# Layer-0 rows interleaved for single loads, and a copy on ACT in place of a second load

## The chip, the core and the metric

The kernel runs on one core of a Trainium2 chip. The metric is the device time of one execution in microseconds. The engines are PE (matrix), DVE (vector), ACT (scalar), POOL (GpSimd) and SP, which here issues nearly all the DMA.

## What is computed

A recommendation tower: 39 embedding rows per sample are gathered, three layers of a compressed interaction network follow, and then a small MLP. The interaction layers are nearly all the work:

```python
x0 = xk = inputs                                  # (1024, 39, 16) as drawn from the tables
for idx, (W, b) in enumerate(params):             # W: 39x39x128, 39x64x128, 39x64x128
    z = einsum('bhd,bkd,hks->bsd', x0, xk, W) + b[None, :, None]
    z = relu(z)
    if idx != 2:
        xk = z[:, :64, :]
        direct.append(z[:, 64:, :])
    else:
        direct.append(z)
logit = sum(concatenate(direct, axis=1), axis=-1)  # then the MLP on [logit, dense_ctx]
```

## The kernel before

The batch of 1024 is cut into 32 steps (`STEPS`) of 32 samples; a step has 32 x 16 = 512 columns (`N`). For each step POOL gathers the embeddings, SP stores them field by field into a scratch in HBM (`x0_dram`, one row of 2 KB per field, the first fields repeated behind the last), and two tiles are loaded back from there.

**Layer 0** uses `x0_shift` and `x0_rep`. Because the products of two fields are symmetric, 20 shifts (`SHIFTS`) cover all pairs. A tile has three slots (`SLOTS`) of 39 partitions, seven tiles (`TILES0`) cover the shifts: slot j, field f holds the rows f + 7j + t in tile t. `load_shifts` (lines 239 to 248) loads each slot by one DMA of 39 rows of 14 KB (12 KB in the last slot, which has six tiles) and a 39-row `x0_rep` beside it: six DMAs. There is one buffer; the loads for step k+1 wait until PE has finished layer 0 of step k (`s_used0`). POOL multiplies (`products0`, line 309), DVE does it for the first two steps (line 558), PE accumulates (line 327).

**Layers 1 and 2** share `x0_pair`: 20 tiles of two fields each, every field broadcast to a block of partitions. Partitions 32 to 95 hold the first field of a pair; 0 to 31 and 96 to 127 both hold the second. `pair_loads` (line 196) makes three DMAs of a part (four tiles; the last part has three and a single field, four DMAs); a step has five parts. `x0_pair` has an even and an odd buffer; part p of step k is loaded once DVE has formed the products of layer 2 of step k-2 for that part (line 252). DVE multiplies a whole part by the layer's input (`products`, line 570, 128 x 2048). Of each layer's ten groups of two tiles five are split: ACT rounds the product (`round_high`, lines 451 and 453), DVE subtracts to get the low part (`low_parts`, lines 582 and 585) and PE multiplies both (lines 358, 359, 363).

**Order by hand.** Each engine runs its program in order. In iteration k (2 to 31) PE does layer 0 of step k, layer 2 of step k-2, layer 1 of step k. DVE does the five parts of layer 2 of step k-2 and then of layer 1 of step k; within a part the product comes first and then the low parts of the part before. ACT does, in turn, the roundings of layer 2 with `relu_next(0, k)` after part 2, then `relu_next(1, k-1)`, then the roundings of layer 1. PE may not start layer 1 of step k before `relu_next(1, k-1)` has read the accumulator (`s_d[1]`). SP issues the store of step k+1, parts 0 and 1 of step k, the layer-0 loads of step k+1, and parts 2 to 4 of step k (lines 268 to 276), all in one queue.

Of the kernel before, what the change touches and what calls it, by code (L numbers as in the profile page):

```python
# [11 lines left out]
B, F, D, S = 1024, 39, 16, 128  # L12
HALF = S // 2
SB = 32
N = SB * D
STEPS = B // SB
# [3 lines left out]
SHIFTS = (F + 1) // 2  # L20
SLOTS = S // F
ROWS0 = SLOTS * F
TILES0 = -(-SHIFTS // SLOTS)
LAST0 = (SHIFTS - SLOTS * (TILES0 - 1)) * F
ROWS_X = F + SHIFTS - 1

# [13 lines left out]
RING = 8  # L42
HRING = 4


GPS = -(-SB // SLOTS)
EB = 4
# [6 lines left out]
MN = 512  # L54
CHUNK = 128
CHUNKS = B // CHUNK


def rows0(t):
    return LAST0 if t == TILES0 - 1 else ROWS0  # L60

# [22 lines left out]
def build(nc, dense, ids, base, table, w0a, w0b, wp, ws, wtail, biases, wt1, bt1, wt2, bt2, wt3, ident, out):  # L86
# [84 lines left out]
    s_scr = [sem(f"x0_stored_{e}") for e in range(EB)]  # L171
    s_shift = sem("shifts_loaded")
    s_pair = [[sem(f"pairs_loaded_{p}_{part}") for part in range(PARTS)] for p in ("even", "odd")]
    s_prod0, s_used0 = sem("layer0_products_ready"), sem("layer0_products_used")
    s_prod, s_used = sem("products_ready"), sem("products_used")
    s_hi, s_lo = sem("high_ready"), sem("low_ready")
# [19 lines left out]
    def pair_loads(i, part):  # L196
        t0 = PT * part
        tiles = min(PT, TILES - 1 - t0)
        x = x0_pair[:, i % 2, :, :]

        def rows(field, partitions, n):
            at = x0_dram[i, field, :]
            return bass.AP(at.tensor, at.offset, [[0, partitions], [1, n * N]])

        loads = [(x[QUAD:3 * QUAD, t0:t0 + tiles, :], rows(t0, 2 * QUAD, tiles)),
                 (x[0:QUAD, t0:t0 + tiles, :], rows(TILES + t0, QUAD, tiles)),
                 (x[3 * QUAD:S, t0:t0 + tiles, :], rows(TILES + t0, QUAD, tiles))]
        if tiles < PT:
            loads.append((x[0:HALF, TILES - 1, :], rows(TILES - 1, HALF, 1)))
        return loads  # L210

    def pairs_loaded(i, part):
        return s_pair[i % 2][part], 16 * (4 if part == PARTS - 1 else 3) * (i // 2 + 1)

    block = nc.Block()
    with block:

        @block.sync
        def _(sp):
            sp.dma_start(idx[:, :], ids).then_inc(s_ids, 16)  # L220
            sp.dma_start(idx_base[:, :], base).then_inc(s_ids, 16)
            sp.dma_start(w_0[:, :, :], w0a).then_inc(s_w0, 16)
            sp.dma_start(stage_0, w0b).then_inc(s_w0, 16)
            for l in range(2):
                sp.dma_start(stage_s[:, l, :, :], ws[l]).then_inc(s_wraw, 16)
                sp.dma_start(stage_t[:, l, :], wtail[l]).then_inc(s_wraw, 16)
            for l in range(2):
                sp.dma_start(w_p[:, l, :, :], wp[l]).then_inc(s_wp, 16)

            def store(i):  # L230
                sp.wait_ge(*emb_ready(i))
                for j in range(SLOTS):
                    cols = GPS * D if j < SLOTS - 1 else (SB - GPS * (SLOTS - 1)) * D
                    at = slice(j * GPS * D, j * GPS * D + cols)
                    sp.dma_start(x0_dram[i, 0:F, at], emb[j * F:(j + 1) * F, i % EB, 0:cols]).then_inc(s_scr[i % EB], 16)  # L235
                    sp.dma_start(x0_dram[i, F:ROWS_X, at],
                                 emb[j * F:j * F + ROWS_X - F, i % EB, 0:cols]).then_inc(s_scr[i % EB], 16)

            def load_shifts(i):
                sp.wait_ge(*stored(i))  # L240
                if i > 0:
                    sp.wait_ge(s_used0, i)
                for j in range(SLOTS):
                    tiles = min(TILES0, SHIFTS - j * TILES0)
                    at = x0_dram[i, j * TILES0, :]
                    sp.dma_start(x0_shift[j * F:(j + 1) * F, 0:tiles, :],  # L246
                                 bass.AP(at.tensor, at.offset, [[N, F], [1, tiles * N]])).then_inc(s_shift, 16)
                    sp.dma_start(x0_rep[j * F:(j + 1) * F, :], x0_dram[i, 0:F, :]).then_inc(s_shift, 16)  # L248

            def load_pairs(i, part):  # L250
                if i >= 2:
                    sp.wait_ge(s_prod, first_group(2, i - 2) + PG * (part + 1))
                for to, of in pair_loads(i, part):
                    sp.dma_start(to, of).then_inc(s_pair[i % 2][part], 16)  # L254

            store(0)
            load_shifts(0)
            sp.wait_ge(s_pad, 1)
            for part in range(PARTS):
                load_pairs(0, part)  # L260
            sp.dma_start(eye[:, :], ident).then_inc(s_eye, 16)
            store(1)
            load_shifts(1)
            for part in range(PARTS):
                load_pairs(1, part)
            store(2)
            load_shifts(2)
            for k in range(2, STEPS):
                if k + 1 < STEPS:
                    store(k + 1)  # L270
                load_pairs(k, 0)
                load_pairs(k, 1)
                if k + 1 < STEPS:
                    load_shifts(k + 1)
                for part in range(2, PARTS):
                    load_pairs(k, part)

            sp.wait_ge(s_mz, 1)
            for at in DENSE_AT:
                sp.dma_start(dense_in[:, :, at:at + DENSE], dense.rearrange("(c p) f -> p c f", p=CHUNK)).then_inc(s_dense, 16)  # L280
            sp.dma_start(w_t1[:, 0:2, :], wt1[0:2 * S, :].rearrange("(k p) j -> p k j", p=S)).then_inc(s_wt, 16)
            for at in DENSE_AT:
                sp.dma_start(w_t1[at:at + DENSE, 2, :], wt1[2 * S:2 * S + DENSE, :]).then_inc(s_wt, 16)
            sp.dma_start(w_t2, wt2.rearrange("(k p) j -> p k j", p=128)).then_inc(s_wt, 16)
            sp.wait_ge(s_mr, 2 * 4 + 2 * 2 + 2)
            sp.dma_start(out.rearrange("b o -> o b"), y_row[:, :]).then_inc(s_out, 16)
            sp.wait_ge(s_out, 16)

        @block.gpsimd
        def _(pool):  # L290
# [12 lines left out]

            def products0(i, t0, t1):
                if t0 == 0:
                    pool.wait_ge(s_shift, 2 * SLOTS * 16 * (i + 1))
                for t in range(t0, t1):
                    n = rows0(t)
                    nc.gpsimd.tensor_tensor(x0_shift[0:n, t, :], x0_shift[0:n, t, :], x0_rep[0:n, :],  # L309
                                            ALU.mult).then_inc(s_prod0, 1)  # L310

            for i in range(4):
# [7 lines left out]
        def _(pe):  # L320
            def layer0(i):
                if i > 0:
                    pe.wait_ge(s_d[0], i)
                for t in range(TILES0):
                    n = rows0(t)
                    pe.wait_ge(s_prod0, TILES0 * i + t + 1)
                    last = nc.tensor.matmul(z_ps[0][:, :], w_0[0:n, t, :], x0_shift[0:n, t, :],  # L327
                                            start=(t == 0), stop=(t == TILES0 - 1))
                last.then_inc(s_used0, 1)

# [105 lines left out]
        def _(act):  # L436
            with nc.allow_non_contiguous_dma("one column of biases"):
# [3 lines left out]
                act.dma_start(bias_t2[:, :], bt2.rearrange("(m p) -> p m", p=128)).then_inc(s_bias, 16)  # L441
                act.dma_start(w_t3[:, :], wt3.rearrange("(m p) o -> p (m o)", p=128)).then_inc(s_bias, 16)

            def round_high(l, i, g):
                k = split_number(l, i, g)
                slot = (first_group(l, i) + g) % RING
# [34 lines left out]
            nc.scalar.copy(wt_hi[0:HALF, :, :], stage_t)  # L481
            nc.scalar.copy(wt_hi[HALF:S, :, :], stage_t).then_inc(s_whi, 1)
            act.wait_ge(s_bias, 96)
            relu_next(0, 0)
            for g in SPLIT:
                round_high(1, 0, g)
            relu_next(0, 1)
            relu_next(1, 0)
            for g in SPLIT:
                round_high(1, 1, g)  # L490
            for k in range(2, SLOTS_ALL):
                for part in range(PARTS):
                    for g in range(PG * part, PG * (part + 1)):
# [1 line left out]
                            round_high(2, k - 2, g)  # L495
                    if k < STEPS and part == 2:
                        relu_next(0, k)
                    if k > STEPS and part == 3:
                        relu_last(k - 3)
                if k <= STEPS:  # L500
                    relu_next(1, k - 1)
                if k < STEPS:
                    for part in range(PARTS):
                        for g in range(PG * part, PG * (part + 1)):
                            if g in SPLIT:
                                round_high(1, k, g)
# [35 lines left out]
        def _(dve):  # L542
# [9 lines left out]
            ring = prod[:, :, :, :].rearrange("p r g n -> p (r g) n")  # L552

            def products0(i):
                dve.wait_ge(s_shift, 2 * SLOTS * 16 * (i + 1))
                for t in range(TILES0):
                    n = rows0(t)
                    nc.vector.tensor_tensor(x0_shift[0:n, t, :], x0_shift[0:n, t, :], x0_rep[0:n, :],  # L558
                                            ALU.mult).then_inc(s_prod0, 1)

            def products(l, i, part):
# [4 lines left out]
                    dve.wait_ge(s_x[l], i + 1)  # L566
                if l == 1:
                    dve.wait_ge(*pairs_loaded(i, part))
                slot = GT * (g % RING)
                nc.vector.tensor_tensor(ring[:, slot:slot + PT, :], x0_pair[:, i % 2, PT * part:PT * (part + 1), :],  # L570
                                        x_dup[l][:, :].unsqueeze(1).to_broadcast([S, PT, N]),
# [132 lines left out]
```

## Time and profile before

| | |
|---|---|
| time, median of 3 runs | 1501.34 us (1498.09 to 1523.99) |
| profiled execution, its own time | 1505.35 us |
| its span | 1503.3 us |
| busy: PE, DVE, POOL, ACT | 1310.0, 1131.9, 695.0, 480.3 us |
| HBM read and written | 229.97 MB, 3.81 MB |
| mean granted clock of PE | 0.944 of full speed |

The profile is one execution. A group line reads: line of the kernel, engine, operation, tile written <- tiles read, shapes, count, then busy us, mean ns of one, then the engine's idle time just before these instructions and who ended it. Timelines are in microseconds from the start of the span. A DMA line ends with the microseconds from its issue to its landing. In a table of windows the last three columns are PE's granted clock, the mean busy share of the 16 DMA engines, and GB/s.

### The profile page before, as it was taken

To read this page: it belongs to the slowest core of one execution; us is meant where nothing else is said; L and a number is where in the kernel's file an instruction comes from. 1 tells how busy PE (TensorE), PEld (TensorE's weight loads), DVE (VectorE), ACT (ScalarE), POOL (GpSimd) and SP (SyncE) were. 2 spreads that over 40 slices of the span, in tenths; PEclk is the share of its full clock that TensorE was granted. 3 is DMA by queue.
4 is the path that set the end of the run, shared out by engine and by line. 5 is a ranking of instruction groups with operands and counts; after the bars stand their busy time and mean duration, and the time that the engine had idled before them with its cause. 6 is when DMAs were issued, how large, how long until landed. Compare 5 with 4: busy or idle time off the path is not lost.

```text
span 1503.3 us, 11041 instructions
## 1 busy us (share of the span) xinstructions
PE 1310.0 (87%) x3640; PEld 704.5 (47%) x3640; DVE 1131.9 (75%) x740; ACT 480.3 (32%) x578; POOL 695.0 (46%) x567
## 2 busy tenths in 40 slices
PE   0768988889988988999988899988889989889979
PEld 0334444444544444554444455544445544445546
DVE  1565877777887877788876778877778888778983
ACT  1122332233332333333332333322333333233434
POOL 6607466544455644445654444555444455522000
PEclk9979999999999999999999999999999999999989
DMA  6988777788777778877777977777787777777510
GB/s 152 184 192 169 155 161 156 142 183 176 155 157 156 166 146 188 168 152 169 166 161 140 189 169 157 165 156 150 159 190 177 154 165 166 158 160 159 136 37 1
DMA packets 65859, 234.59 MB, mean 156 GB/s; under 512 B 23706, under 2 KB 34735, under 8 KB 45674
## 3 DMA queue, kind: packets, MB, share of 16 engines
q1 hardware_dynamic: 53034, 231.19, 69.6%
q0 software_dynamic: 11264, 2.70, 2.6%
q8 instruction: 29, 0.48, 0.2%
q10 hardware_dynamic: 1504, 0.01, 0.1%
q14 instruction: 28, 0.23, 0.1%
HBM read 229.97 MB, written 3.81 MB: 156 GB/s over the span
## 4 chain that ended last, share of the span: by engine, by line
DMA 37%; PE 34%; DVE 15%; SPq 8%; issue 4%; POOL 2%; DVEq 0%; ACT 0%
DMA x_pair<-x_scratch 34%; PE z_ps L351 13%; DVE prod L570 9%; PE z_ps L327 8%; DVE low L585 5%; PE z_ps L363 4%; SPq L254 3%; PE z_ps L358 2%; PE z_ps L359 2%; SPq L248 2%; SPq L246 2%; DMA x_scratch<-emb 2%; POOL emb L301 2%; PE z_ps L367 1%; SPq L235 1%
## 5 line engine op out<-in xcount | busy, mean ns | idle before, releaser
L570 DVE TENSOR_TENSOR prod<-x_pair,x_dup 128x2048 f32<-128x2048 f32 x320 | 730.1, 2282 | 295.5 <-DMA x_pair<-x_scratch 244.0
L351 PE MATMUL z_ps<-prod,w_p 128*128 128x512 f32 x1280 | 641.7, 626 | 17.3 <-ACT direct L477 9.2
L309 POOL TENSOR_TENSOR x_shift<-x_shift,x_rep 117x512 f32<-117x512 f32 (+1 forms) x210 | 289.6, 1415 | 578.1 <-DMA x_rep<-x_scratch 578.1
L453 ACT CAST high<-prod 128x1024 fp32r<-128x1024 f32 x256 | 267.9, 1046 | 769.7 <-DVE prod L570 765.2
L301 POOL DMA_INDIRECT emb<-tables,idx x352 | 404.4, 1149 | 103.9 <-issue 103.6
L351 PEld LDWEIGHTS z_ps<-prod,w_p 128*128 128x128 f32 x1280 | 254.6, 199 | 225.4 <-issue 186.3
L585 DVE TENSOR_TENSOR low<-prod,high 128x1024 fp32r<-128x1024 f32 x256 | 329.0, 1285 | 0.0
L358 PE MATMUL z_ps<-high,w_hi 128*128 128x512 f32 x512 | 317.1, 619 | 0.0
L363 PE MATMUL z_ps<-low,w_hi 128*128 128x512 f32 x512 | 172.4, 419 | 116.6 <-DVE low L585 116.5
L327 PE MATMUL z_ps<-x_shift,w 117*128 117x512 f32 (+1 forms) x448 | 205.3, 610 | 57.1 <-DVE x_shift L558 51.3
L359 PE MATMUL z_ps<-high,w_lo 128*128 128x512 f32 x512 | 205.2, 401 | 0.0
L363 PEld LDWEIGHTS z_ps<-low,w_hi 128*128 128x128 f32 x512 | 97.1, 198 | 154.8 <-DVE low L585 134.9
L327 PEld LDWEIGHTS z_ps<-x_shift,w 117*128 117x128 f32 (+1 forms) x448 | 87.1, 196 | 156.1 <-issue 148.1
L358 PEld LDWEIGHTS z_ps<-high,w_hi 128*128 128x128 f32 x512 | 101.6, 198 | 79.5 <-issue 61.0
L359 PEld LDWEIGHTS z_ps<-high,w_lo 128*128 128x128 f32 x512 | 100.0, 195 | 78.1 <-issue 66.5
L451 ACT CAST high<-prod 64x512 fp32r<-64x512 f32 x64 | 39.7, 620 | 133.5 <-DVE prod L570 122.0
L466 ACT ACTIVATE x_dup<-z_ps,bias 64x512 f32<-64x512 f32 x64 | 41.5, 648 | 84.0 <-PE z_ps L327 82.8
L367 PE MATMUL z_ps<-prod,w_p 128*128 128x512 f32 x128 | 65.4, 592 | 0.0
L582 DVE TENSOR_TENSOR high<-prod,high 64x512 fp32r<-64x512 f32 x64 | 43.8, 685 | 2.0
L470 ACT ACTIVATE direct<-z_ps,bias 64x512 f32<-64x512 f32 x64 | 43.9, 685 | 1.6
L467 ACT ACTIVATE x_dup<-z_ps,bias 64x512 f32<-64x512 f32 x64 | 41.7, 652 | 0.8
L367 PEld LDWEIGHTS z_ps<-prod,w_p 128*128 128x128 f32 x128 | 24.3, 190 | 30.6 <-issue 29.4
(55 smaller groups left out, 271.7 us busy)
## 6 DMA issues: line engine op xcount, KB each, us to landing
x_pair<-x_scratch SPq DMA_DIRECT2D x128, 512.0 KB, 13.2
x_pair<-x_scratch SPq DMA_DIRECT2D x256, 256.0 KB, 14.6
x_shift<-x_scratch SPq DMA_DIRECT2D x64, 546.0 KB
x_shift<-x_scratch SPq DMA_DIRECT2D x32, 468.0 KB
x_pair<-x_scratch SPq DMA_DIRECT2D x32, 384.0 KB, 19.3
x_pair<-x_scratch SPq DMA_DIRECT2D x64, 192.0 KB, 19.9
x_rep<-x_scratch SPq DMA_DIRECT2D x96, 78.0 KB
emb<-tables,idx POOLq DMA_INDIRECT x352, 4.2
```

What stands on the lines that cost most here:

```text
L254: sp.dma_start(to, of).then_inc(s_pair[i % 2][part], 16)
L301: pool.indirect_dma_start(emb[:, i % EB, g * D:(g + 1) * D], None, table[:, :], bass.IndirectOffsetOnAxis(ap=idx[:, at:at + 1], axis=0)).t ...
L309: nc.gpsimd.tensor_tensor(x0_shift[0:n, t, :], x0_shift[0:n, t, :], x0_rep[0:n, :], ALU.mult).then_inc(s_prod0, 1)
L327: last = nc.tensor.matmul(z_ps[0][:, :], w_0[0:n, t, :], x0_shift[0:n, t, :], start=(t == 0), stop=(t == TILES0 - 1))
L351: last = nc.tensor.matmul(z, w_p[:, w, PLAIN_TILES.index(GT * g + t), :], prod[:, slot, t, :], start=(g == 0 and t == 0), stop=False)
L358: nc.tensor.matmul(z, w_hi[:, w, at, :], high[:, k % HRING, t, :], start=False, stop=False)
L359: nc.tensor.matmul(z, w_lo[:, w, at, :], high[:, k % HRING, t, :], start=False, stop=False)
L363: last = nc.tensor.matmul(z, w_hi[:, w, at, :], low[:, slot, t, :], start=False, stop=False)
L367: nc.tensor.matmul(z, w_p[:, w, NP - 1, :], prod[:, slot, 0, :], start=False, stop=False)
L453: nc.scalar.copy(high[:, k % HRING, :, :], prod[:, slot, :, :]).then_inc(s_hi, 1)
L570: nc.vector.tensor_tensor(ring[:, slot:slot + PT, :], x0_pair[:, i % 2, PT * part:PT * (part + 1), :], x_dup[l][:, :].unsqueeze(1).to_broa ...
L585: nc.vector.tensor_tensor(low[:, slot, :, :], prod[:, slot, :, :], high[:, k % HRING, :, :].bitcast(FP32), ALU.subtract).then_inc(s_lo, 1)
```

## The change

It has two parts. The partitions of the layer-0 tiles are renumbered, so that the three slots of one field lie side by side (partition 3f + j), and `load_shifts` becomes two DMAs of 117 rows; all seven tiles now have 117 rows, the empty slot with zero weights, and the scratch gets one more row. And `pair_loads` no longer loads partitions 96 to 127: ACT copies them from partitions 0 to 31 (`double_pairs`), a new `s_double` tells DVE, and the copies are placed by hand in ACT's order: parts 0 to 2 of step k after layer 2's parts 2 to 4, parts 3 and 4 at the head of layer 1's first two parts.

```diff
-ROWS_X = F + SHIFTS - 1
+ROWS_X = F + SLOTS * TILES0 - 1
+DOUBLE_AFTER = 2
@@ pair_loads
-                 (x[0:QUAD, t0:t0 + tiles, :], rows(TILES + t0, QUAD, tiles)),
-                 (x[3 * QUAD:S, t0:t0 + tiles, :], rows(TILES + t0, QUAD, tiles))]
+                 (x[0:QUAD, t0:t0 + tiles, :], rows(TILES + t0, QUAD, tiles))]
@@ load_shifts
-                for j in range(SLOTS):
-                    tiles = min(TILES0, SHIFTS - j * TILES0)
-                    at = x0_dram[i, j * TILES0, :]
-                    sp.dma_start(x0_shift[j * F:(j + 1) * F, 0:tiles, :],
-                                 bass.AP(at.tensor, at.offset, [[N, F], [1, tiles * N]])).then_inc(s_shift, 16)
-                    sp.dma_start(x0_rep[j * F:(j + 1) * F, :], x0_dram[i, 0:F, :]).then_inc(s_shift, 16)
+                at = x0_dram[i, 0, :]
+                sp.dma_start(x0_shift[:, :, :], bass.AP(at.tensor, at.offset, [[N, F], [TILES0 * N, SLOTS], [1, TILES0 * N]])
+                             ).then_inc(s_shift, 16)
+                sp.dma_start(x0_rep[:, :], bass.AP(at.tensor, at.offset, [[N, F], [0, SLOTS], [1, N]])).then_inc(s_shift, 16)
@@ ACT
+            def double_pairs(i, part):
+                act.wait_ge(*pairs_loaded(i, part))
+                t0 = PT * part
+                tiles = slice(t0, t0 + min(PT, TILES - 1 - t0))
+                nc.scalar.copy(x0_pair[3 * QUAD:S, i % 2, tiles, :], x0_pair[0:QUAD, i % 2, tiles, :]).then_inc(s_double, 1)
...
             for k in range(2, SLOTS_ALL):
                 for part in range(PARTS):
...
                     if k < STEPS and part == 2:
                         relu_next(0, k)
+                    if k < STEPS and part >= DOUBLE_AFTER:
+                        double_pairs(k, part - DOUBLE_AFTER)
...
                 if k <= STEPS:
                     relu_next(1, k - 1)
                 if k < STEPS:
                     for part in range(PARTS):
+                        if PARTS - DOUBLE_AFTER + part < PARTS:
+                            double_pairs(k, PARTS - DOUBLE_AFTER + part)
                         for g in range(PG * part, PG * (part + 1)):
                             if g in SPLIT:
                                 round_high(1, k, g)
@@ DVE, products
                     dve.wait_ge(*pairs_loaded(i, part))
+                    dve.wait_ge(s_double, PARTS * i + part + 1)
```

In steps 0 and 1 the copies of parts 1 to 4 stand at the head of each part's roundings, that of part 0 ahead of the relus.

## Rows read from the trace of the kernel before

**Rows 1.** The page's part 4, shares of the span by line of the chain:
```profile
DMA x_pair<-x_scratch 34%; PE z_ps L351 13%; DVE prod L570 9%; PE z_ps L327 8%; DVE low L585 5%; PE z_ps L363 4%; SPq L254 3%; PE z_ps L358 2%; PE z_ps L359 2%; SPq L248 2%; SPq L246 2%; DMA x_scratch<-emb 2%; POOL emb L301 2%; PE z_ps L367 1%; SPq L235 1%
```
**Rows 2.** Waits: who waited for what, us in total, times, longest.
```profile
DVE prod L570 <- DMA x_pair<-x_scratch: 244.0, 44, 11.1
```
**Rows 3.** Timeline of SP: start, duration, line, what is issued, count.
```profile
737.07 4.62 SPq L254 DMA_DIRECT2D x_pair<-x_scratch  x6
...
744.55 0.30 SPq L246 DMA_DIRECT2D x_shift<-x_scratch  x1
...
746.98 5.81 SPq L254 DMA_DIRECT2D x_pair<-x_scratch  x10
```
**Rows 4.** Timeline of DVE, from part 2 of layer 1 on.
```profile
765.62 2.29 DVE L570 TENSOR_TENSOR prod<-x_pair,x_dup 128x2048 f32<-128x2048 f32 x1 [7.45 <-DMA x_pair<-x_scratch]
...
769.99 2.27 DVE L570 TENSOR_TENSOR prod<-x_pair,x_dup 128x2048 f32<-128x2048 f32 x1
...
773.32 2.27 DVE L570 TENSOR_TENSOR prod<-x_pair,x_dup 128x2048 f32<-128x2048 f32 x1
...
777.25 2.27 DVE L570 TENSOR_TENSOR prod<-x_pair,x_dup 128x2048 f32<-128x2048 f32 x1
779.55 0.68 DVE L582 TENSOR_TENSOR high<-prod,high 64x512 fp32r<-64x512 f32 x1
```
**Rows 5.** Timeline of ACT in the same step.
```profile
751.34 0.65 ACT L466 ACTIVATE x_dup<-z_ps,bias 64x512 f32<-64x512 f32 x1
...
754.03 1.04 ACT L453 CAST high<-prod 128x1024 fp32r<-128x1024 f32 x1 [0.67 <-DVE prod L570]
...
767.94 1.04 ACT L453 CAST high<-prod 128x1024 fp32r<-128x1024 f32 x1 [9.82 <-DVE prod L570]
```
**Rows 6.** Timeline of PE in the same step.
```profile
738.30 6.17 PE L327 MATMUL z_ps<-x_shift,w 117*128 117x512 f32 x14
...
760.15 1.88 PE L351 MATMUL z_ps<-prod,w_p 128*128 128x512 f32 x4
...
770.12 1.20 PE L363 MATMUL z_ps<-low,w_hi 128*128 128x512 f32 x2 [4.06 <-DVE low L585]
...
781.99 6.17 PE L327 MATMUL z_ps<-x_shift,w 117*128 117x512 f32 x14
```
**Rows 7.** DMA issues, the 256 KB loads of parts 0, 1 and 2.
```profile
x_pair<-x_scratch SPq DMA_DIRECT2D x1, 256.0 KB, 5.5
x_pair<-x_scratch SPq DMA_DIRECT2D x1, 256.0 KB, 6.2
...
x_pair<-x_scratch SPq DMA_DIRECT2D x1, 256.0 KB, 6.7
x_pair<-x_scratch SPq DMA_DIRECT2D x1, 256.0 KB, 8.6
...
x_pair<-x_scratch SPq DMA_DIRECT2D x1, 256.0 KB, 16.3
x_pair<-x_scratch SPq DMA_DIRECT2D x1, 256.0 KB, 17.4
```
**Rows 8.** Groups of instructions by line: the ACT cast of 2048 elements.
```profile
L480 ACT CAST w_hi<-prod 128x2048 fp32r<-128x2048 f32 x1 | 1.9, 1897 | 8.9 <-DMA prod<-w_tail 8.9
```
**Rows 9.** Windows of 1 us: weights, layer-0 rows (first of three, then the next), pairs.
```profile
11.00:12.00 1.00, 0.00 (x0) 0.00 (x0) 0.72 (x1) 0.00 (x0) 1.00 (x1) 1.00 1.15 361
104.00:105.00 1.00, 1.00 (x5) 0.67 (x4) 1.00 (x2) 0.95 (x1) 0.00 (x0) 1.00 0.85 186
...
107.00:108.00 1.00, 1.00 (x6) 0.63 (x5) 1.00 (x2) 0.62 (x1) 0.00 (x0) 1.00 0.20 31
764.00:765.00 1.00, 1.00 (x4) 0.41 (x3) 0.00 (x0) 0.00 (x0) 1.00 (x2) 1.00 0.87 262
```
**Rows 10.** Timeline of POOL: the layer-0 products of the next step.
```profile
761.54 9.67 POOL L309 TENSOR_TENSOR x_shift<-x_shift,x_rep 117x512 f32<-117x512 f32 x7 [16.86 <-DMA x_rep<-x_scratch]
```
**Rows 11.** Timeline of DVE in the first steps.
```profile
132.48 2.29 DVE L570 TENSOR_TENSOR prod<-x_pair,x_dup 128x2048 f32<-128x2048 f32 x1 [10.40 <-PE z_ps L363]
```

More of the change, by code:

```diff
@@ L23 @@
 TILES0 = -(-SHIFTS // SLOTS)
-LAST0 = (SHIFTS - SLOTS * (TILES0 - 1)) * F
-ROWS_X = F + SHIFTS - 1
+ROWS_X = F + SLOTS * TILES0 - 1
 TILES = (F + 1) // 2
@@ L56 @@
 CHUNKS = B // CHUNK
-def rows0(t):
-    return LAST0 if t == TILES0 - 1 else ROWS0
 SLOTS_ALL = STEPS + 2
@@ L173, in build @@
     s_pair = [[sem(f"pairs_loaded_{p}_{part}") for part in range(PARTS)] for p in ("even", "odd")]
+    s_double = sem("second_fields_doubled")
     s_prod0, s_used0 = sem("layer0_products_ready"), sem("layer0_products_used")
@@ L212, in pairs_loaded @@
     def pairs_loaded(i, part):
-        return s_pair[i % 2][part], 16 * (4 if part == PARTS - 1 else 3) * (i // 2 + 1)
+        return s_pair[i % 2][part], 16 * (3 if part == PARTS - 1 else 2) * (i // 2 + 1)
     block = nc.Block()
@@ L305, in products0 @@
                 if t0 == 0:
-                    pool.wait_ge(s_shift, 2 * SLOTS * 16 * (i + 1))
+                    pool.wait_ge(s_shift, 32 * (i + 1))
                 for t in range(t0, t1):
-                    n = rows0(t)
-                    nc.gpsimd.tensor_tensor(x0_shift[0:n, t, :], x0_shift[0:n, t, :], x0_rep[0:n, :],
+                    nc.gpsimd.tensor_tensor(x0_shift[:, t, :], x0_shift[:, t, :], x0_rep[:, :],
                                             ALU.mult).then_inc(s_prod0, 1)
@@ L324, in layer0 @@
                 for t in range(TILES0):
-                    n = rows0(t)
                     pe.wait_ge(s_prod0, TILES0 * i + t + 1)
-                    last = nc.tensor.matmul(z_ps[0][:, :], w_0[0:n, t, :], x0_shift[0:n, t, :],
+                    last = nc.tensor.matmul(z_ps[0][:, :], w_0[:, t, :], x0_shift[:, t, :],
                                             start=(t == 0), stop=(t == TILES0 - 1))
@@ L483, in _ @@
             act.wait_ge(s_bias, 96)
+            double_pairs(0, 0)
             relu_next(0, 0)
-            for g in SPLIT:
-                round_high(1, 0, g)
+            for part in range(PARTS):
+                if part > 0:
+                    double_pairs(0, part)
+                for g in range(PG * part, PG * (part + 1)):
+                    if g in SPLIT:
+                        round_high(1, 0, g)
+            double_pairs(1, 0)
             relu_next(0, 1)
             relu_next(1, 0)
-            for g in SPLIT:
-                round_high(1, 1, g)
+            for part in range(PARTS):
+                if part > 0:
+                    double_pairs(1, part)
+                for g in range(PG * part, PG * (part + 1)):
+                    if g in SPLIT:
+                        round_high(1, 1, g)
             for k in range(2, SLOTS_ALL):
@@ L554, in products0 @@
             def products0(i):
-                dve.wait_ge(s_shift, 2 * SLOTS * 16 * (i + 1))
+                dve.wait_ge(s_shift, 32 * (i + 1))
                 for t in range(TILES0):
-                    n = rows0(t)
-                    nc.vector.tensor_tensor(x0_shift[0:n, t, :], x0_shift[0:n, t, :], x0_rep[0:n, :],
+                    nc.vector.tensor_tensor(x0_shift[:, t, :], x0_shift[:, t, :], x0_rep[:, :],
                                             ALU.mult).then_inc(s_prod0, 1)
@@ L673 @@
     for shift in range(SHIFTS):
-        slot, t = divmod(shift, TILES0)
+        j, t = divmod(shift, TILES0)
         k = (h + shift) % F
-        w0_hk[slot * F:(slot + 1) * F, t] = w0[h, k]
+        w0_hk[j::SLOTS, t] = w0[h, k]
         if shift:
-            w0_kh[slot * F:(slot + 1) * F, t] = w0[k, h]
+            w0_kh[j::SLOTS, t] = w0[k, h]
     p = np.arange(S)
```

## Prediction

> **What bounds the kernel now.** I read the page first: its chain puts 34% of the span on the loads into x_pair, then 13% and 8% on PE's lines 351 and 327 and 9% on DVE's products, so transfers and engines take turns [rows 1]. The sums of waits then say where: DVE's products (L570) stood 244.0 us for x_pair loads in 44 waits, about 8 us in each of some 30 steps [rows 2]. So I followed one step on four timelines. From one layer-0 matmul block of PE to the next, 738.30 to 781.99, is 43.7 us [rows 6]; 30 such steps make most of the span. I call T0 the end of the first block, 744.47.
>
> SP issues the loads of parts 0 and 1 at 737.07, the layer-0 rows (x_shift, x_rep) at 744.55, after PE has freed their buffer at T0, and parts 2 to 4 from 746.98 on, behind them in the same queue [rows 3]. x_rep has landed at 761.54, when POOL starts [rows 10]; part 2 lands at about 765.5, and DVE, idle 7.45 us, starts its product at 765.62 [rows 4]. I call the landing of part 2 L2: T0 + 21.0. DVE's lateness passes to PE, which has run ahead into layer 1 since 760.15 and then stands 4.06 us for the low part [rows 6]. From 765.62 to the end of the next layer 0 (781.99 + 6.17 = 788.16) are 22.5 us. The step is 21.0 + 22.5 = 43.5 us and a little for the wake-up. What the change does to L2, and to the work behind L2, decides.
>
> **What gets shorter: the transfers ahead of L2.** Each part loses one load of 256 KB (192 in part 4). The landing times of the two 256 KB loads of one part, with issues 0.58 us apart (10 in 5.81 us, rows 3), lie 6.2 - 5.5 + 0.6 = 1.3 us apart in part 0, 8.6 - 6.7 + 0.6 = 2.5 in part 1 and 17.4 - 16.3 + 0.6 = 1.7 in part 2 [rows 7]. The second is the one that goes. Part 1's gap already holds the start of the layer-0 load behind it, so I take 1.3 there too: 1.3 + 1.3 + 1.7 = 4.3 us. Bounds: as bytes only, a quarter of 1 MB at 262 GB/s [rows 9], 1.0 us a part, 3.0 us; by all three gaps as they stand, 5.5 us.
>
> The Trainium skill ("SBUF — State Buffer", "Door 1: The DMA port swizzle") speaks against this gain: partitions 0 to 31 and 32 to 63 share the same 8 of 16 ports, so dropping the load to 96 to 127 leaves the fuller half with its 512 KB per part. By it the loads would save nothing; by the rows the two 256 KB loads of a part land one after the other, and dropping one saves its gap. I go by the rows and keep the other as a rival.
>
> Layer 0: six loads become two. In an undisturbed stretch the first x_shift load moves 186 KB in each of 3 us, 13 rows of 14,336 B a microsecond, and then comes a microsecond with 31 KB, the x_rep load and the change from one load to the next [rows 9]. Three such rounds are 11.7 us, which is also 749.8 to 761.54 in the step followed (749.8 is the landing of part 1, whose last issue, at about 741.2, has the 8.6) [rows 7, 10]. The merged load has 117 rows, 9.0 us at 13 a microsecond, though it carries one more row tile of 39 rows x 2 KB; one x_rep load of 117 rows takes 0.9 us if the change of loads is what costs, 2.7 if its rows do. Together 9.9 to 11.7: saved 0 to 1.8, I take 1.0. The far bound is the fastest load of the trace, 361 GB/s on 16 engines into 128 partitions [rows 9], 22.6 KB a microsecond each: 9 rows each in 5.7 us, saving 5.1. The rows nearest are the load's own, so I stay at 1.0. The four SP issues saved (0.4 us each) gain nothing: the queue is full until 749.8. Sum: L2 comes 4.3 + 1.0 = 5.3 us earlier (3.0 to 10.6), at T0 + 15.7.
>
> **What gets longer: the work behind L2.** The copy on ACT isn't in the trace; the nearest row is L480, 2048 elements per partition in 1.90 us [rows 8]. Bounds: the 1.04 of a rounding with half the elements [rows 5], and the 2.29 of DVE's product over as many [rows 4]. I take 1.9 for 32 partitions as for 128, and 1.5 for part 4, which copies three tiles. Five copies a step, 9.1 us, would be covered by ACT's idle time (9.82 us before one rounding in the step followed, rows 5) if they stood there. They don't. The copy of part 2 stands behind the rounding of layer 2's last group and ahead of relu_next(1, k-1), and ACT is in order. ACT gets there at about T0 + 8 (before, relu_next started at 751.34, T0 + 6.9 [rows 5]; two copies are ahead of it now, partly in idle time) and blocks until L2. Queued behind the wait are relu_next(1, k-1), the copy of part 3 and the rounding of group 1 of layer 1. For the first waits PE: layer 1 may not start before the old z is read (it started at 760.15 [rows 6]; now it can't before L2 + 4). For the last waits DVE: low_parts of part 0 stands ahead of part 2's product. So after L2: copy 1.9 + three relus 2.0 (751.34 to 753.36) + copy 1.9 + rounding 1.05 [rows 5] + low part 1.1 (3.33 from product to product less the product's 2.2, rows 4) + wake-ups 0.2 = 8.1 us until part 2's product starts, where it was 0.1.
>
> After that DVE sets the pace: part 3 after 3.33 and part 4 after 3.33, as from 769.99 to 773.32, the next layer's part 0 after 3.93, the tail's low part 2.30 later and 0.68 long [rows 4]: 13.6. PE has all its remaining groups in the same time (from L2 + 4 to L2 + 21.7 for a layer that took 760.15 - 744.47 = 15.7 us before [rows 6]). Last matmul 0.43 (one of 14 in 6.17, rows 6) and layer 0 with 6.1: 20.1 instead of 22.5, since PE no longer trails. Total behind L2: 8.1 + 20.1 = 28.2 against 22.6.
>
> **The sum.** New step: 15.7 + 28.2 = 43.9 us against 43.7. The transfers give 5.3, ACT's place in the chain takes 28.2 - 22.6 = 5.6, which leaves +0.2 us rounded, in each of the 29 steps (k = 2 to 30) in which layer-0 rows stand ahead of part 2: +6 us. First steps: at 132.48 DVE stood 10.40 us because PE had waited for late layer-0 rows [rows 11]; with 6.5 us less of pair loads ahead of them (5 x 1.3) a part of this goes, while each part of steps 0 and 1 now chains product, rounding and copy, up to 1.9 more for each of 8 parts, half of it in waits. I take -6 (between +5 and -12). Sum 0. A copy at its bounds, two of them in the link, would move a step by -1.7 or +0.8 us, -49 or +23 in all. The profiled execution took 1505.35 us, span 1503.3 and 2 around it; it lies 0.3% over the median of 1501.34. Forecast: 1503.
>
> **Rivals.** *Even* (the forecast): saving between 4.5 and 6.4 us ahead of L2, 1471 to 1531 us. *ACT's new link wins*: the dropped loads are worth their bytes only and the merged load nothing, 3.0 us saved; step 46.2, 29 x 2.5 = +73, with the first steps about 1570. It decides below 4.3 us saved; for it speaks that x_shift rows keep their 13 a microsecond, against it the gaps of 1.7 and 2.5 us. *The transfers win*: gaps as measured (5.5) and a merged load at 9.9 us (1.8) save 7.3; step 41.9, 29 x -1.8 = -52, about 1447; at the rate of the 128-partition load 10.6 would be saved, step 38.6, 1350. Against the latter: nothing on x_shift's rows ever went that fast. *The dropped loads save nothing*, so the change doesn't do what it says: only 1.0 is saved, step 48.2, +130, about 1630. It is what the port rule named above would make; the landing gaps speak against it.
>
> **Chances.** Even 0.41, ACT's link 0.26, transfers 0.27 (0.05 of it near 1350), no saving 0.06. A kernel like this is told from no change at about 2%, 30 us: faster 0.27, same 0.41, slower 0.32. For 8 in 10 I leave out the no-saving case (0.06), the extreme of the transfers (0.05 and a little) and the top of ACT's case: 1430 to 1570. The forecast's own range is 1471 to 1531.
>
> **What would show it.** On ACT's timeline: the copy of part 2 starting with a wait for x_pair of some 7 us in every step, relu_next(1) 2 us later, at about T0 + 18. On DVE: the wait in front of part 2's product named ACT instead of x_pair. On PE: a new wait on L351 for ACT L470 of about 4 us a step where the wait for L585 shrinks. L2 at T0 + 15.7; x_rep, as POOL's start shows, at about T0 + 13. Copies of 1.9 us. I'm wrong if ACT doesn't stand at part 2, if L2 moves by under 4 or over 6.5 us, or if the step's rest after part 2's product isn't near 20 us.

## The result

The changed kernel takes 1451.07 us (median of 4 runs, 1441.31 to 1463.22) against 1512.43 of the kernel before beside it: a ratio of 0.9635, 95% interval 0.9548 to 0.9722. Ratios compare only executions in the faster of the chip's two states, so they differ a little from the quotients of the medians. The kernel is 3.6% faster. The forecast was 1503, no change; the time lies outside the forecast's own 1471 to 1531 and inside the wider 1430 to 1570, nearest to the rival "the transfers win" (1447). The profiled execution has a span of 1439.2 us, 64 less than before.

The chain that ended last, by line, answers to [rows 1]:

```profile
DMA x_pair<-x_scratch 19%; PE z_ps L345 19%; PE z_ps L321 12%; PE z_ps L357 6%; DVE prod L584 4%; PE z_ps L352 4%; PE z_ps L353 4%; DVE low L599 3%; ACT x_pair L442 3%; PE z_ps L361 2%; ACT high L453 2%; SPq L242 1%; ACT direct L470 1%; SPq L244 1%; ACT x_dup L466 1%
```

The x_pair loads fell from 34% to 19%, and ACT's copy (L442) is on the chain. The waits of the changed kernel (who waited for what, us in total, times, longest) answer to [rows 2]:

```profile
DVE low L599 <- ACT high L453: 226.9, 30, 10.0
...
ACT x_pair L442 <- DMA x_pair<-x_scratch: 174.0, 31, 23.8
...
PE z_ps L345 <- ACT direct L470: 47.5, 30, 4.2
```

DVE no longer waits for x_pair: ACT does, and DVE waits for ACT. One step, from four timelines of the changed kernel, PE, POOL, ACT and DVE in turn (start, duration, line, operation):

```profile
737.72 6.17 PE L321 MATMUL z_ps<-x_shift,w 117*128 117x512 f32 x14
...
762.57 1.98 PE L345 MATMUL z_ps<-prod,w_p 128*128 128x512 f32 x4 [2.83 <-ACT direct L470]
...
780.82 6.17 PE L321 MATMUL z_ps<-x_shift,w 117*128 117x512 f32 x14
...
754.93 8.64 POOL L304 TENSOR_TENSOR x_shift<-x_shift,x_rep 117x512 f32<-117x512 f32 x7 [16.50 <-DMA x_rep<-x_scratch]
...
758.58 1.90 ACT L442 COPY x_pair<-x_pair 32x2048 f32<-32x2048 f32 x1 [6.47 <-DMA x_pair<-x_scratch]
760.50 0.65 ACT L466 ACTIVATE x_dup<-z_ps,bias 64x512 f32<-64x512 f32 x1
...
762.54 1.90 ACT L442 COPY x_pair<-x_pair 32x2048 f32<-32x2048 f32 x1
764.46 1.04 ACT L453 CAST high<-prod 128x1024 fp32r<-128x1024 f32 x1
765.53 1.48 ACT L442 COPY x_pair<-x_pair 32x1536 f32<-32x1536 f32 x1
...
765.54 1.23 DVE L599 TENSOR_TENSOR low<-prod,high 128x1024 fp32r<-128x1024 f32 x1 [9.09 <-ACT high L453]
766.68 2.28 DVE L584 TENSOR_TENSOR prod<-x_pair,x_dup 128x2048 f32<-128x2048 f32 x1
```

T0 is 737.72 + 6.17 = 743.89. ACT stands at the copy of part 2 until 758.58, the landing L2; then copy, three relus, copy, rounding, low part, and part 2's product at 766.68, 8.1 us after L2. The next T0 is 780.82 + 6.17 = 786.99, so 28.4 us lie behind L2, as in every one of the 24 steps read, where the prediction had 28.2. L2 stands at T0 + 14.7 here. From one such block to the next the changed kernel needs 41.81 us (24 steps from 284.42 to 1287.94), the kernel before 43.76 (23 steps from 261.88 to 1268.46). So L2 lies on average at 41.8 - 28.4 = T0 + 13.4, and 1.95 us a step, 57 us in 29 steps, carry the gain; the other 7 lie outside the steps averaged. The first steps were forecast to give 6: the third layer-0 block starts 7.8 us earlier than before (112.1 against 119.9).

### The profile page after: what moved, and what is told of

Its sections match the earlier page's. It is cut to its first block, busy times and chain, and to the rows that moved or that the text cites. A ratio compares the mean times of both kernels' runs of the same rounds, so it can differ in the third digit from the quotient of the medians.

```text
span 1439.2 us, 11039 instructions
## 1 busy us (share of the span) xinstructions
PE 1303.3 (91%) x3640; PEld 679.2 (47%) x3640; DVE 1114.6 (77%) x740; ACT 770.7 (54%) x738; POOL 693.4 (48%) x567
## 4 chain that ended last, share of the span: by engine, by line
PE 50%; DMA 20%; ACT 9%; DVE 8%; issue 8%; SPq 4%; POOL 1%; DVEq 0%; ACTq 0%
DMA x_pair<-x_scratch 19%; PE z_ps L345 19%; PE z_ps L321 12%; PE z_ps L357 6%; DVE prod L584 4%; PE z_ps L352 4%; PE z_ps L353 4%; DVE low L599 3%; ACT x_pair L442 3%; PE z_ps L361 2%; ACT high L453 2%; SPq L242 1%; ACT direct L470 1%; SPq L244 1%; ACT x_dup L466 1%
## 5 line engine op out<-in xcount | busy, mean ns | idle before, releaser
L584 DVE TENSOR_TENSOR prod<-x_pair,x_dup 128x2048 f32<-128x2048 f32 x320 | 730.1, 2282 | 38.4 <-ACT x_pair L442 17.1
L345 PE MATMUL z_ps<-prod,w_p 128*128 128x512 f32 x1280 | 625.0, 611 | 62.3 <-ACT direct L470 47.5
L304 POOL TENSOR_TENSOR x_shift<-x_shift,x_rep 117x512 f32<-117x512 f32 x210 | 264.1, 1290 | 505.2 <-DMA x_rep<-x_scratch 505.2
L599 DVE TENSOR_TENSOR low<-prod,high 128x1024 fp32r<-128x1024 f32 x256 | 312.9, 1222 | 226.9 <-ACT high L453 226.9
L297 POOL DMA_INDIRECT emb<-tables,idx x352 | 428.3, 1217 | 104.0 <-issue 103.6
L442 ACT COPY x_pair<-x_pair 32x2048 f32<-32x2048 f32 (+1 forms) x160 | 290.0, 1812 | 177.2 <-DMA x_pair<-x_scratch 174.0
L345 PEld LDWEIGHTS z_ps<-prod,w_p 128*128 128x128 f32 x1280 | 244.8, 193 | 270.1 <-issue 179.2
L352 PE MATMUL z_ps<-high,w_hi 128*128 128x512 f32 x512 | 302.0, 590 | 21.8 <-ACT high L453 21.8
L321 PE MATMUL z_ps<-x_shift,w 117*128 117x512 f32 x448 | 199.1, 596 | 37.4 <-DVE x_shift L571 37.4
L321 PEld LDWEIGHTS z_ps<-x_shift,w 117*128 117x128 f32 x448 | 85.5, 191 | 131.7 <-issue 128.5
L357 PEld LDWEIGHTS z_ps<-low,w_hi 128*128 128x128 f32 x512 | 87.2, 188 | 71.2 <-DVE low L599 59.1
L361 PE MATMUL z_ps<-prod,w_p 128*128 128x512 f32 x128 | 65.4, 592 | 0.0
L470 ACT ACTIVATE direct<-z_ps,bias 64x512 f32<-64x512 f32 x64 | 43.8, 684 | 1.6
```

The costliest lines, as they stand in the source:

```text
L297: pool.indirect_dma_start(emb[:, i % EB, g * D:(g + 1) * D], None, table[:, :], bass.IndirectOffsetOnAxis(ap=idx[:, at:at + 1], axis=0)).t ...
L304: nc.gpsimd.tensor_tensor(x0_shift[:, t, :], x0_shift[:, t, :], x0_rep[:, :], ALU.mult).then_inc(s_prod0, 1)
L321: last = nc.tensor.matmul(z_ps[0][:, :], w_0[:, t, :], x0_shift[:, t, :], start=(t == 0), stop=(t == TILES0 - 1))
L345: last = nc.tensor.matmul(z, w_p[:, w, PLAIN_TILES.index(GT * g + t), :], prod[:, slot, t, :], start=(g == 0 and t == 0), stop=False)
L352: nc.tensor.matmul(z, w_hi[:, w, at, :], high[:, k % HRING, t, :], start=False, stop=False)
L357: last = nc.tensor.matmul(z, w_hi[:, w, at, :], low[:, slot, t, :], start=False, stop=False)
```

## The experiments

Diffs are against the changed kernel, and shortened. "Us a step" is a difference of ratios times 1515 us (the kernel before) over 30 steps, 1% being 0.5 us. "x_rep" is the mean time from T0 to POOL's start on the layer-0 products, over the 15 to 26 steps of a trace between 250 and 1300 us; "step" is the mean distance of these steps.

| kernel | median us | ratio (95%) | x_rep, us after T0 | step, us |
|---|---|---|---|---|
| before | 1512.43 | 1 | 17.1 | 43.8 |
| changed | 1451.07 | 0.9635 (0.9548 to 0.9722) | 10.4 | 41.8 |
| a_merge_only | 1410.43 | 0.9255 (0.919 to 0.932) | 14.4 | 41.1 |
| b_drop_only | 1610.64 | 1.0564 (1.0498 to 1.0631) | 15.7 | 47.6 |
| c_copies_later | 1332.56 | 0.8772 (0.8724 to 0.882) | 10.6 | 38.2 |
| d_thirds_by_rows | 1616.33 (one run) | | 15.6 | 47.6 |
| e_thirds_by_tiles | 1522.65 | 1.0067 (1.0026 to 1.0108) | 12.3 | 44.4 |
| f_slots_strided | 1539.37 (two runs) | 1.0167 (1.0079 to 1.0255) | 12.9 | 45.1 |
| g_drop_copies_later | 1475.13 | 0.975 (0.9684 to 0.9815) | 15.5 | 42.6 |
| h_loads_kept | 1550.29 | 1.0226 (1.0152 to 1.03) | 12.9 | 46.3 |
| i_slot_major | 2140.47 (two runs) | 1.4189 (1.407 to 1.4307) | 33.1 | 64.2 |

The profiled execution of h_loads_kept took 1568.84 us, 1.2% over its median, so its step is some 0.6 us too long in this table, and the times decide on it.

**The two parts alone.** a_merge_only has the merged layer-0 loads and neither the dropped loads nor the copies:

```diff
+                 (x[3 * QUAD:S, t0:t0 + tiles, :], rows(TILES + t0, QUAD, tiles))]
...
-            double_pairs(k, ...)        # no copies on ACT, and DVE doesn't wait for s_double
```

> Only the first part of the change: layer-0 rows interleaved and loaded by two DMAs; the pairs keep three loads per part and ACT copies nothing. In the changed kernel part 2 landed about 13 us after the end of layer 0 (T0) instead of 21, where 15.7 was forecast; the question is which loads gave it. Theory M (the merged layer-0 load gives most, about 5 us): x_rep lands about 12 us after T0 (17 before), part 2 about 16.3 us after it, and without ACT's link DVE starts part 2's product 0.1 us later, so PE never runs dry and a step falls to PE's own 38 us: 43.8 - 38 = 5.8 us in 29 steps, span about 1335 to 1350. Rival P (the dropped pair loads give most, the merged load 1 to 2 us as forecast): part 2 lands at T0 + 19.5, step 42.3, span about 1455 to 1475.

b_drop_only keeps the six layer-0 loads of the kernel before, and has the dropped loads and the copies:

```diff
-                sp.dma_start(x0_shift[:, :, :], ...)
-                sp.dma_start(x0_rep[:, :], ...)
+                for j in range(SLOTS):
+                    tiles = min(TILES0, SHIFTS - j * TILES0)
+                    at = x0_dram[i, j * TILES0, :]
+                    sp.dma_start(x0_shift[j * F:(j + 1) * F, 0:tiles, :], ...)
+                    sp.dma_start(x0_rep[j * F:(j + 1) * F, :], x0_dram[i, 0:F, :])
```

> Only the second part: partitions 96 to 127 copied by ACT in the order of the changed kernel, layer-0 rows loaded by six DMAs as before. Theory M: the dropped loads bring part 2 forward by 3 to 4.3 us, to T0 + 17 to 18, ACT's link takes 5.6 us (28.2 us from part 2's landing to the next end of layer 0), so a step is 45 to 46.5 us and the span 1540 to 1575, slower than before. Rival P: the dropped loads bring 6 to 7 us, part 2 at T0 + 14.5, step 42.8, span 1465 to 1480. Either way ACT's copy of part 2 should stand waiting for x_pair, by 9 to 11 us under M.

In the order chosen here, the change is two changes of opposite sign. Merging alone gains 7.5%, 3.8 us a step; dropping the loads in exchange for the copies loses 5.6%, 2.8 us a step. Neither number was among those expected: a lies between the two theories, b above both (47.6 us a step, where the slower theory had 45 to 46.5). In b, ACT stands still longer at the copy, as its timeline shows, and PE waits with it:

```profile
758.90 1.90 ACT L449 COPY x_pair<-x_pair 32x2048 f32<-32x2048 f32 x1 [10.49 <-DMA x_pair<-x_scratch]
...
762.89 3.48 PE L352 MATMUL z_ps<-prod,w_p 128*128 128x512 f32 x4 [6.38 <-ACT direct L477]
...
781.14 6.17 PE L328 MATMUL z_ps<-x_shift,w 117*128 117x512 f32 x14
```

From the copy's start at 758.90 to the end of the next block at 787.31 are 28.4 us again (28.4 to 29.1 in the steps of b): the part behind L2 nearly keeps its length, though L2 comes later. What lies ahead of L2 can be read from the landings of the pair loads and POOL's start, as means over the steps of each trace, in us:

| kernel | part 1 lands, after T0 | x_rep, after part 1 | part 2 lands, after x_rep | sum: L2, after T0 |
|---|---|---|---|---|
| before | 4.5 | 12.6 | 4.3 | 21.4 |
| a_merge_only | 4.8 | 9.6 | 4.4 | 18.8 |
| b_drop_only | 3.2 | 12.6 | 3.2 | 19.0 |
| changed | 2.4 | 8.0 | 3.0 | 13.4 |

The middle column is the layer-0 rows: six loads take 12.6 us, with three pair loads a part or two; the merged pair takes 8.0 in the changed kernel and 9.6 in a; why a's is slower stays open. The columns beside it are the pair parts. Two loads a part instead of three brought 21.4 - 19.0 = 2.4 us here, not 4.3.

**The third loads kept beside the copies.** h_loads_kept writes partitions 96 to 127 by DMA and again by ACT, which prices the link and the dropped loads apart:

```diff
-                 (x[0:QUAD, t0:t0 + tiles, :], rows(TILES + t0, QUAD, tiles))]
+                 (x[0:QUAD, t0:t0 + tiles, :], rows(TILES + t0, QUAD, tiles)),
+                 (x[3 * QUAD:S, t0:t0 + tiles, :], rows(TILES + t0, QUAD, tiles))]
```

> The changed kernel with the third load of every pair part kept, beside ACT's copies, which then write the same values again: ACT's link is paid for and its loads are not saved. Theory: each step's loads ahead of part 2's landing are 3 to 4.3 us longer, the 28.4 us behind it stay, a step of 44.8 to 46.1, time 1540 to 1580; against the run without copies (1410) that prices ACT's link at 4.5 to 5.9 us a step. Rival, by which a load on the second 32 partitions costs nothing beside the one on the first: 1435 to 1465.

As expected, and the rival falls: the third loads cost 1.0226 - 0.9635, 3.0 us a step, give or take 0.6 by the two intervals. Against a, which differs by the copies alone, ACT's link costs 1.0226 - 0.9255, 4.9 us a step.

**ACT's order.** c_copies_later takes the copies of parts 2 to 4 out of the way of the relus and of the first roundings:

```diff
-                    if k < STEPS and part >= DOUBLE_AFTER:
-                        double_pairs(k, part - DOUBLE_AFTER)
+                    if k < STEPS and part in (2, 3):
+                        double_pairs(k, part - 2)
...
-                        if PARTS - DOUBLE_AFTER + part < PARTS:
-                            double_pairs(k, PARTS - DOUBLE_AFTER + part)
                         for g in range(PG * part, PG * (part + 1)):
                             if g in SPLIT:
                                 round_high(1, k, g)
+                        if part == 1:
+                            double_pairs(k, 2)
+                            double_pairs(k, 3)
+                        if part == 2:
+                            double_pairs(k, 4)
```

> The changed kernel with ACT's order altered: the copy of part 2 no longer stands ahead of relu_next(1, k-1) and the roundings of parts 0 and 1, but behind them, with part 3's copy next and part 4's after the rounding of part 2. Theory: the price of the copies is their place. Then part 2's product starts 2.0 us after its landing instead of 8.1, PE's wait for ACT L470 and DVE's wait for ACT L453 go, PE has its first groups to do while the loads land, and a step is PE's own 38 us: span about 1330 to 1350. Rival: the copies cost by their 9 us of ACT time, wherever they stand: step and span stay within 1% of the changed kernel's 41.8 us and 1439.

As the theory had it (span 1333.0, step 38.2), and the rival falls: this is the fastest kernel of the study, 12.3% under the kernel before. Part 2 lands at 738.10 in the step shown (SP's issue and its time to landing). On the timelines (ACT, DVE, PE) the relus have run by then, ACT is at the last rounding, and after it one copy is all that stands before the product:

```profile
737.88 1.05 ACT L453 CAST high<-prod 128x1024 fp32r<-128x1024 f32 x1 [1.17 <-DVE prod L587]
738.95 1.90 ACT L442 COPY x_pair<-x_pair 32x2048 f32<-32x2048 f32 x1
...
740.98 2.29 DVE L587 TENSOR_TENSOR prod<-x_pair,x_dup 128x2048 f32<-128x2048 f32 x1 [1.96 <-ACT x_pair L442]
...
757.50 6.17 PE L321 MATMUL z_ps<-x_shift,w 117*128 117x512 f32 x14
...
PE 88%; DMA 4%; DVE 3%; ACT 2%; issue 1%; POOL 1%; SPq 1%; DVEq 0%
```

The last line is the chain by engine: PE is the bound now. Against a, the copies now pay for themselves: 0.9255 - 0.8772, 2.4 us a step. g_drop_copies_later has the same order with the six layer-0 loads of b_drop_only:

```diff
 (load_shifts as in b_drop_only, ACT's order as in c_copies_later)
```

> The six loads of layer 0 as in the kernel before, the pairs' third loads dropped, and ACT's copies behind relu_next(1, k-1) and the first roundings. If the transfers and ACT's order each have a price of their own: pair part 2 lands at T0+18.5 as in the run with the copies ahead, behind it stand before's 22.6 us and one copy with its hand-over, 2.1, so a step of 43.2 and 1460 to 1520. If ACT's order alone is what the change loses and wins by: a step near 38 to 39 and under 1400.

1475.13 and a step of 42.6: as the first theory had it (43.2). The order is worth 1.0564 - 0.975, 4.1 us a step with the six layer-0 loads and 0.9635 - 0.8772, 4.4 with the merged ones. Without the merged loads the better order alone gains 2.5%; both are needed for 12.3%.

**Why the merged load is quick.** Three kernels cut the x_shift load in three and leave x_rep whole. d_thirds_by_rows by 39 neighbouring partitions:

```diff
-                sp.dma_start(x0_shift[:, :, :], ...)
+                for c in range(3):
+                    at = x0_dram[i, c * third, :]
+                    sp.dma_start(x0_shift[c * F:(c + 1) * F, :, :], ...)
```

> The changed kernel with the merged x_shift load cut into three of 39 neighbouring partitions each (13 fields x 3 slots), one x_rep load behind them. It asks why the merged load is quick. Theory S (how many partitions one load spans): each third runs as slowly as the 39-row loads before, 13 rows a microsecond, so x_rep lands about 3 to 4 us later than in the changed kernel (first steps: 10.3 us from the first issue there, 13 to 14 here), a step is about 45 us, span 1520 to 1550. Rival C (each further load costs a change-over of 0.5 to 0.9 us): x_rep lands 1 to 1.8 us later, step 43 to 43.6, span 1475 to 1495. Rival O (the order of rows, three neighbours of one field after another, is what helps): nothing changes, 1439.

e_thirds_by_tiles, over all partitions, by tiles:

```diff
-                sp.dma_start(x0_shift[:, :, :], ...)
+                for t0, t1 in ((0, 3), (3, 5), (5, 7)):
+                    at = x0_dram[i, t0, :]
+                    sp.dma_start(x0_shift[:, t0:t1, :], ...)
```

> The changed kernel, with its one load of x_shift cut into three, each over all 117 partitions and a part of the tiles (0 to 2, 3 and 4, 5 and 6); x_rep stays one load. If the spread over the partitions is what makes the merged load quick, x_rep lands some 7 to 9 us after part 1 as in the changed kernel, and the time is 1435 to 1475. If the number of loads in line is what counts, x_rep lands some 13 us after part 1 and the time is 1560 to 1620, as with three loads of 39 neighbouring partitions.

f_slots_strided, one load for each slot, to every third partition:

```diff
-                sp.dma_start(x0_shift[:, :, :], ...)
+                for j in range(SLOTS):
+                    of = x0_dram[i, j * TILES0, :]
+                    sp.dma_start(x0_shift[j::SLOTS, :, :], ...)
```

> The changed kernel, with its one load of x_shift cut into three by slot: each holds the rows of one slot, as the loads of the kernel before do, but puts its 39 rows on every third partition of 117 instead of on 39 neighbours. If the spread over the partitions is what counts: x_rep 7 to 9 us after part 1, time 1440 to 1480. If the number of loads, or the 39 rows of one, is what counts: 13 us, 1560 to 1620.

Neither theory wins alone: d's time (one run) lies above all three of its forecasts, e and f fall between theirs. d, with three loads of 39 neighbours and one x_rep, has x_rep at T0 + 15.6, as late as b with three and three (15.7): the number of x_rep loads is worth nothing that shows. d and f have the same count, size (546 KB) and length of rows and differ in where the 39 rows go: spread over 117 partitions they save 15.6 - 12.9 = 2.7 us. (They also fetch the rows in another order; but the loads of before and of b, which fetch 39 fields of one slot as f does, are as slow as d's, below.) From three spread loads to one, 12.9 (f) or, with shorter rows, 12.3 (e) to 10.4, come another 1.9 to 2.5. Here x_rep's landings are those of whole steps with other work around them, so the sizes are of this kernel. Windows of 1 us while x_shift is on its way (granted clock, DMA share and GB/s at the end), two of d and then three of the changed kernel, each under its own fence:

```profile
747.00:748.00 1.00, 1.00 (x5) 0.76 (x4) 1.00 (x2) 0.97 (x2) 0.00 (x0) 1.00 0.85 186
748.00:749.00 1.00, 1.00 (x3) 0.38 (x2) 1.00 (x2) 1.00 (x1) 0.00 (x0) 1.00 1.14 186
```

```profile
747.00:748.00 1.00, 1.00 (x3) 0.39 (x3) 1.00 (x2) 1.00 (x1) 0.00 (x0) 1.00 0.85 358
748.00:749.00 1.00, 1.00 (x4) 0.57 (x3) 1.00 (x1) 0.97 (x2) 0.00 (x0) 1.00 0.99 369
749.00:750.00 1.00, 1.00 (x6) 0.82 (x5) 1.00 (x2) 0.97 (x2) 0.00 (x0) 1.00 0.93 326
```

The same rows of 14 KB go at 186 GB/s to 39 neighbours, as in [rows 9], and at 358 in the first of the merged load's windows, at the same busy share of the DMA engines (the next two windows hold three packets of pair loads each). Each row is one packet of the trace, so the packets of 14 KB time the load itself: a row takes 1.2 us in the kernel before, 1.1 in b and d, 0.73 in f and 0.62 in the changed kernel, on average over all steps, with 10 to 12 rows on their way at once in each. So the spread makes each row quicker. i_slot_major shows what the interleaving is for: two merged loads, but slot after slot as before:

```diff
-                sp.dma_start(x0_shift[:, :, :], bass.AP(..., [[N, F], [TILES0 * N, SLOTS], [1, TILES0 * N]]))
+                sp.dma_start(x0_shift[:, :, :], bass.AP(..., [[TILES0 * N, SLOTS], [N, F], [1, TILES0 * N]]))
...
-        w0_hk[j::SLOTS, t] = w0[h, k]
+        w0_hk[slot * F:(slot + 1) * F, t] = w0[h, k]
```

> The changed kernel with its two merged loads, but the rows of layer 0 in the order of the kernel before, slot after slot, 39 partitions each, so that the slot is the outermost dimension of both loads. If merging and the spread over 117 partitions alone make the load quick, the order of the rows changes nothing: x_rep lands at T0+10.6, time 1435 to 1470. If the interleaving is what makes it quick, x_rep lands later than the 15.8 us of the six loads, and the time is over 1600; were the load carried at a quarter of the rate of the changed kernel's windows (188 to 369 GB/s), its 1638 KB alone would take 18 to 35 us, x_rep land at T0+25 or later, and the time be 1850 or more. The Trainium skill, DMA: Bandwidth & Descriptors, section Why a DMA increments its semaphore by 16 and not by 1, lets the slowest dimension decide how many engines share a load: 13 for an outer 39, 3 for an outer 3. That speaks for the second.

2140.47 us, 42% slower than before, with the same bytes in the same number of loads. PE's and POOL's timelines show one step, and two windows the rate while x_shift alone is on its way:

```profile
738.62 6.17 PE L321 MATMUL z_ps<-x_shift,w 117*128 117x512 f32 x14
...
777.83 8.59 POOL L304 TENSOR_TENSOR x_shift<-x_shift,x_rep 117x512 f32<-117x512 f32 x7 [38.50 <-DMA x_rep<-x_scratch]
...
748.00:749.00 1.00, 1.00 (x3) 0.38 (x2) 1.00 (x2) 1.00 (x1) 0.00 (x0) 1.00 0.17 57
...
757.00:758.00 1.00, 1.00 (x4) 0.47 (x4) 0.34 (x1) 0.00 (x0) 0.00 (x0) 1.00 0.19 72
```

x_rep is in at 777.83 - 744.79 = T0 + 33.0, and in these windows 0.17 to 0.19 of 16 DMA engines are busy, about three, where the first of the changed kernel's windows has 0.85, thirteen to fourteen. By the packets, x_shift takes 27.6 us here (three rows at once, 0.70 us each) against 6.4 in the changed kernel, 4.3 times as long. So the order of the rows decides, and merging without it would have been a heavy loss. The Trainium skill (DMA: Bandwidth & Descriptors, "Why a DMA increments its semaphore by 16 and not by 1") gives the outermost 39 thirteen engines and the outermost 3 three, and these traces agree: 13 to 3 is 4.3.

## Why the prediction was wrong, point by point

**The link on ACT: right.** The copy of part 2 waits 6.47 us in the step shown, 5.2 on average (some 7 were said), a copy takes 1.90 us (1.9) and the short one 1.48 (1.5), ACT gets to it at 758.58 - 6.47 = T0 + 8.2 (8), DVE's wait, now at the low part ahead of part 2's product, changed its name from x_pair to ACT, 28.4 us lie behind L2 (28.2), in the changed kernel as in b. PE's new wait is 2.83 us in this step and 47.5 / 30 = 1.6 on average, not 4, since L2 came 1 us earlier in this step than forecast, and 2.3 on average. Alone the link costs 4.9 us a step in the time (h against a), where the prediction's term was 5.6.

**The dropped loads: right in kind, a little large.** The term was 4.3 us, with bounds of 3.0 and 5.5; they are worth 3.0 us with the merged loads (h against the changed kernel) and 2.4 ahead of L2 without (b). The rival that they save nothing falls with h. The port rule of the Trainium skill (SBUF — State Buffer, "Door 1: The DMA port swizzle"), from which it came, tells how many ports one load reaches; the prediction took it across loads that land one after another, and there it doesn't decide.

**The merged layer-0 load: this step failed.** The term was 1.0 us, between 0 and 1.8, with a far bound of 5.1. In its place x_rep came 15.7 - 10.4 = 5.3 us earlier (b against the changed kernel), 4.6 of them in the load itself (12.6 to 8.0 us behind part 1, where 11.7 to 10.7 was said); the time repeats it as 1.0564 - 0.9635, 4.7 us a step. a, without the copies, gained 3.8. The prediction took 13 rows a microsecond as the rate of these rows, because "the rows nearest are the load's own". But the row of 186 GB/s belonged to a load to 39 neighbouring partitions, and the change spread it over 117 and made one load of three: the first is worth 2.7 us (d to f), the second 2.5 (f to the changed kernel). The window of the weight load, 361 GB/s into 128 partitions [rows 9], was the right one to lean on, though it stood farther from the load by name: x_shift's 117 rows took 6.4 us, where that bound said 5.7 and the term 9.0. It was in the text as a bound and was given a weight of 0.05. The same page of the Trainium skill would have moved it: by "Door 1", 39 neighbours reach 8 to 11 of the 16 ports, and 117 partitions, or every third of them, reach all. The traces of d and f agree in sign, 2.7 us; the prediction used this rule on the pair loads, where it didn't decide, and not here.

**The sum.** Ahead of L2, 5.3 us saved became 21.4 - 13.4 = 8.0, behind it 5.6 lost became 28.4 - 22.4 = 6.0 (43.8 - 21.4 = 22.4 before). The step shrank by 2.0 instead of growing by 0.2, and 29 x 2.2 = 64 us is more than the 52 by which 1503 missed 1451. The prediction named this sign itself: it called itself wrong if L2 moved by over 6.5 us. The path and the waits were the right ones; one term's size turned the sign. That the rival "the transfers win" stood at 1447 is partly luck: its 7.3 us were 5.5 of pair loads and 1.8 of the merge, where the traces have 3.4 and 4.6 (before against changed, by columns), and by its own terms, 1503 - 52, it comes to 1451. The terms also don't add up freely: the merge is worth 3.8 us a step without the copies and 4.7 with them.

## What to carry to other kernels

Take the rate of a load from a row that resembles it in where its rows go, not only in what they hold: before one is merged or cut, ask what the outermost dimension and the spread over partitions will be. A copy that saves a load belongs in its engine's order behind all work that doesn't need the load; here moving a few lines of order was worth more than the whole change. When a change has two parts, run each alone: this one held a gain of 7.5% and a loss that took half of it.

## What the hardware showed that was not expected

The same 117 rows of 14 KB, in three loads of 39, cost 2.7 us more to neighbouring partitions than to every third partition (1.1 us a row against 0.73), and in one load they took 27.6 us instead of 6.4 when the slots stood outermost, on about three DMA engines instead of thirteen.

PE's granted clock fell to its lower level (0.50, 1.2 GHz) within the 6.38 us in b in which PE stood idle, from 756.51 on, and came back to 1.00 (2.4 GHz) in the window from 766. Windows of b, the granted clock third from the end:

```profile
758.00:759.00 1.00, 0.00 (x0) 0.00 (x0) 0.00 (x0) 0.10 (x1) 1.00 (x2) 1.00 0.87 209
759.00:760.00 1.00, 0.00 (x0) 0.00 (x0) 0.00 (x0) 1.00 (x1) 1.00 (x2) 0.56 0.72 172
...
764.00:765.00 1.00, 1.00 (x3) 0.48 (x2) 0.00 (x0) 0.97 (x2) 0.81 (x2) 0.50 0.04 10
...
766.00:767.00 1.00, 1.00 (x5) 0.64 (x4) 1.00 (x1) 1.00 (x1) 0.70 (x2) 1.00 0.09 8
```

After the 2.83 us in the changed kernel it stayed at 1.00. In this step of b the slow stretch cost nothing that shows: four matmuls took 3.48 us instead of 1.98, but they lay beside ACT's and DVE's chain, and the 28.4 us behind L2 are the same.
